# Moving the attention's buffers and the FFN's inner parts by 64 bytes, to multiples of 128

## What was changed

One buffer of 64 bytes a partition is allocated ahead of the attention's buffers and the FFN's inner ones. It is never read or written. `den` (1024 bytes), `keys` and `rows` (32768 bytes each) come first and are not moved, nor are `w_all` and the other buffers of the row stage. Behind them, `v_hi`, `v_lo`, `slot_p`, `pT`, `q_buf`, `x_in` and `wq`, and in the same memory later `w_lo_rest`, `gelu`, `gate`, `h_hi[1]`, `h_hi[2]`, `h_lo[1]`, `h_lo[2]`, `z2T` and `y_out`, all move up by 64 bytes: from 64 bytes past a multiple of 128 to a multiple of 128. The small buffers behind `wq` move too. `ident`, `x1`, `xb`, `z1`, `o_in`, `o_tmp` and `o_sum` stay where they were.

```diff
@@ -127,6 +127,7 @@
         self.o_tmp = sb("o_tmp", [P, 2 * P], FP32)
         self.o_sum = sb("o_sum", [P, 2 * P], FP32)
         self.v_unscale = sb("v_unscale", [P, 1], FP32)
+        sb("align", [P, 16], FP32)
 
         self.y_ps = ctx.enter_context(nc.psum_tensor("y_ps", [P, 4, P], FP32))
         self.x1_ps = ctx.enter_context(nc.psum_tensor("x1_ps", [P, BT], FP32))
```

## What the kernel has to compute

```python
x = hidden_states                                   # (32, 256, 128)
q = x @ Wq.T + bq
scores = einsum('bshd,hmd->bshm', q, memory_keys) / sqrt(128)       # 4096 slots
mem_out = einsum('bshm,hmd->bshd', softmax(scores), memory_values)
x = layernorm(x + mem_out @ Wo.T + bo)
h = silu((x @ w1.T) * s1) * ((x @ w2.T) * s2)       # 128 -> 512
h = gelu((h @ h1.T) * s_h1)                         # 512 -> 512
h = gelu((h @ h2.T) * s_h2)                         # 512 -> 512
x = layernorm(x + (h @ w3.T) * s3)                  # 512 -> 128
```

## Baseline

| | before |
|---|---|
| median of 3 runs | 1117.59 us |
| the profiled execution | 1117.46 us |
| its span | 1115.5 us |
| PE busy | 1079.3 us (97%) |
| PE weight loads busy | 770.6 us (69%) |
| DVE busy | 972.2 us (87%) |
| ACT busy | 903.1 us (81%) |
| POOL busy | 643.0 us (58%) |
| granted TensorE clock | 0.996 |

### Its profile

How to read it: one execution, slowest core, us unless ns; L and a number is a source line. 1 busy time by engine, 2 the same in 40 slices (tenths; PEclk the granted TensorE clock), 3 DMA queues, 4 the chain that set the end, 5 groups by cost and what they waited for, 6 DMA issues and landing times.

```text
span 1115.5 us, 20017 instructions
## 1 busy us (share of the span) xinstructions
PE 1079.3 (97%) x5324; PEld 770.6 (69%) x5324; DVE 972.2 (87%) x1806; ACT 903.1 (81%) x1609; POOL 643.0 (58%) x617
## 2 busy tenths in 40 slices
PE   6899999999999999999999999979999999999996
PEld 5666666666666666666666666646888888888875
DVE  6999999999999999999999899897888887888884
ACT  6787788878887888888878878788788888888883
POOL 0487888888888888888888888760211211121111
PEclk9999999999999999999999999999999999999998
DMA  6879888988988889888888998891010010011000
GB/s 202 203 185 212 198 201 210 209 200 202 209 203 206 203 207 210 200 202 209 206 203 204 212 200 188 193 255 55 12 46 28 28 56 28 28 35 50 11 13 27
DMA packets 83957, 165.89 MB, mean 149 GB/s; under 512 B 19664, under 2 KB 47824, under 8 KB 83792
## 3 DMA queue, kind: packets, MB, share of 16 engines
q1 hardware_dynamic: 71536, 154.29, 58.7%
q10 hardware_dynamic: 12384, 11.16, 3.5%
HBM read 22.76 MB, written 8.39 MB: 28 GB/s over the span
## 4 chain that ended last, share of the span: by engine, by line
PE 42%; SPq 13%; issue 11%; POOL 10%; ACT 10%; DMA 6%; DVE 5%; ACTq 1%; POOLq 0%; DVEq 0%
PE ring L1090 13%; SPq L380 12%; PE ring L1091 12%; POOL pT L549 10%; DMA slot_p<-rows 6%; ACT rows L629 5%; ACT pT L638 4%; PE o_ps L1017 2%; PE s_ps L1045 2%; PE s_ps L1043 2%; PE s_ps L1044 2%; PE o_ps L1020 2%; PE o_ps L1022 2%; DVE rows L795 2%; DVE rows L828 1%
## 5 line engine op out<-in xcount | busy, mean ns | idle before, releaser
L549 POOL TENSOR_TENSOR pT<-slot_p,pT 128x512 f16<-128x512 f32 x482 | 546.0, 1167 | 124.4 <-ACT pT L638 124.3
L638 ACT ACTIVATE pT<-slot_p 128x512 f16<-128x512 f32 x512 | 296.5, 617 | 73.8 <-DMA slot_p<-rows 68.6
L828 DVE TENSOR_SCALAR_CACHE_REDUCE rows<-s_ps 128x1024 f32<-128x1024 f32 x256 | 309.4, 1209 | 40.5 <-DMA slot_p<-rows 19.9
L795 DVE STREAM_TRANSPOSE rows<-rows 128x1024 f32<-128x1024 f32 x256 | 316.9, 1239 | 5.9 <-issue 4.1
L629 ACT ACTIVATE rows<-rows,bias 128x1024 f32<-128x1024 f32 x256 | 291.6, 1139 | 6.4 <-DVE bias L836 5.9
L1043 PE MATMUL s_ps<-keys,q_buf 128*128 128x512 f32 x512 | 249.2, 487 | 6.8 <-DVE rows L828 3.5
L1017 PE MATMUL o_ps<-pT,v_hi 128*128 128x512 f16 x512 | 197.4, 385 | 13.3 <-POOL pT L549 6.6
L1045 PE MATMUL s_ps<-keys,q_buf 128*128 128x512 f32 x512 | 202.4, 395 | 0.0
L1044 PE MATMUL s_ps<-keys,q_buf 128*128 128x512 f32 x512 | 201.1, 393 | 0.0
L1020 PE MATMUL o_ps<-pT,v_lo 128*128 128x256 f16 x1024 | 196.1, 273 | 0.0
L1022 PE MATMUL o_ps<-pT,v_hi 128*128 128x512 f16 x512 | 194.6, 380 | 0.0
(11 more groups left out here) (110 smaller groups left out, 1329.2 us busy)
## 6 DMA issues: line engine op xcount, KB each, us to landing
slot_p<-rows SPq DMA_DIRECT2D x1024, 128.0 KB, 3.0
x_in<-in_x SPq DMA_DIRECT2D x16, 256.0 KB, 3.4
x_in<-in_xT ACTq DMA_DIRECT2D x30, 128.0 KB, 3.3
out<-y_out SPq DMA_DIRECT2D x15, 256.0 KB, 2.4
o_scratch<-o_sum ACTq DMA_DIRECT2D x29, 128.0 KB, 2.7
o_in<-o_scratch SPq DMA_DIRECT2D x14, 256.0 KB, 3.1
z<-in_w_all ACTq DMA_DIRECT2D x25, 113.0 KB, 2.7
rows<-in_w_all SPq DMA_DIRECT2D x1, 2816.0 KB, 12.1
```

The lines of the kernel that those rows point to most:

```text
L549: nc.gpsimd.tensor_tensor(halves(s % RING, 1), slots_first(pp, s), halves(s % RING, 0), ALU.subtract).then_inc(split, 1)
L638: nc.scalar.activation(halves(s % RING, 0), slots_first(pp, s), ACT.Copy).then_inc(highed, 1)
L795: nc.vector.transpose(row_piece(tile, k), row_piece(tile, k)).then_inc(turned, 1)
L828: nc.vector.tensor_scalar(row_piece(tile, k), s_ps[:, j % 2, :], 1.0, None, ALU.mult, ALU.max, accum_out=part_max[:, tile, k:k + 1]).then_ ...
```

## Measured

The kernel needs nearly the same time, 0.46% less.

The kernel after the change took 1112.09 us (median of six runs, 1110.87 to 1112.77) beside 1117.08 us for the kernel before, measured next to it. The ratio is 0.9954, with a 95% interval of 0.9941 to 0.9967: 5.0 us, or 0.46%, are gone.

A forecast was written before the change was run, and what follows sets the result against it. The prediction took TensorE to bound the kernel in both parts, attention and FFN. From 1117.6 us it took 3 us for the FFN and 1.5 for the attention: 1113 us, range 1106 to 1118.5.

The forecast's parts named there:

- the FFN's term: FFN: matmuls whose moving operand is h_hi or h_lo get faster; 3 us off the kernel.
- 640 FFN matmuls gain 5 ns, 3 us: FFN: about 640 matmuls go from the 233 ns of h_hi and h_lo towards the 228 of keys; 3 us in all.
- If the offset is the cause: FFN: condition that h_hi and h_lo lying 64 bytes off a multiple of 128 makes their matmuls 5 ns slower.
- 0 to 3 ns each: Attention: 2048 products with pT and v and 1536 with q_buf as weights may gain this; 1.5 us booked.
- The bound of 10 us: Attention: upper end of the 0 to 10 us that products with pT and v and with q_buf may gain.
- Whatever the shift does to the DMA's landing is off the path: Attention: faster exchanges into the slots can bring at most 6.6 us, PE's waits on POOL's low parts.
- Elementwise rows show no effect: FFN: subtraction writing h_lo from gelu takes 686 ns, the same with output in keys 688 ns; no effect of the offset.
- The way to a slower kernel: Buffers share phase with keys and rows, engines meet in memory; 1024 f16 matmuls lose 3 ns each, 1120.5 us; slower 0.10.

## Afterwards

### Why the prediction came out right, and which of its steps did not

The forecast was 1113 us, 4.6 less than before, and the kernel took 1112.09, 5.0 less than the kernel before beside it. That the sum came so close is in part luck: the FFN's term had its size from the trace but not its reason, and the attention's was a pick near the low end of 0 to 10 us.

**The main cause.** In the FFN a float32 matmul of 512 columns takes some 5 ns more when its moving operand's start address differs from its stationary operand's modulo 256 bytes. The residue of an address is its remainder modulo 256. Before the change h_hi and h_lo, the moving operands of the FFN's inner layers, had the residue 64 and the weights in w_all 128; the change brought h to 128. With h_hi, h_lo and what lies behind them moved alone the kernel gained 3.8 us (1114.33 beside 1118.11), and the FFN, taken from the first to the last transpose of z2T (14 of its 16 blocks), went from 300.8 to 297.7 us. With all buffers moved by 128 bytes more, relations kept, the gain stayed (1111.28 beside 1117.38). With w_all and the small buffers behind it moved away by 64 bytes and h left in its new place it was gone (1117.31 beside 1117.38). With nothing moved, but three quarters of the reads of h started 192 bytes earlier, at the residue of w_all (a kernel for timing alone, as its products belong to other tokens), the FFN took 299.1 us: 1.7 of the 2.4 us that these reads' share would be. Started 64 bytes earlier instead, at residue 0 and so still off w_all, the same reads gave 0.7 us (300.1). So the relation of the two addresses is shown to count; what happens inside the chip, and why the reads alone don't bring the whole, is open.

**"640 FFN matmuls gain 5 ns, 3 us."** The size was right. The pace went from 233 to 228 ns and the FFN shortened by 2.9 us between these transposes, 3.2 from its first to its last product with h. It could be read off the trace before, since the same instruction ran at both paces there.

**"If the offset is the cause."** The reason behind the size was wrong. The prediction took the offset of the moving operand from a multiple of 128 as the suspect. Moved by 192 bytes in the place of 64, h also lay on a multiple of 128, and the FFN took 300.5 us after 300.8: no gain. And the reads of the keys, moved 64 bytes down in the attention, cost about 1 us and not the 6.7 that 5 ns for each of 1344 matmuls would give. What separated the fast stretch from the slow one was the relation to the weights.

**The attention, "0 to 3 ns each", of which 1.5 us was booked.** Its share was 1.8 us (1116.32 beside 1118.11 with the attention's buffers alone, interval 0.9 to 2.9). The bound of 10 us was rounded down (3584 matmuls at 3 ns are 10.8). But the share isn't the sum of small gains that was named. The float16 products with pT and v did not get faster, 387 ns after 385. With q as stationary operand the interval between two of a step's three score products fell, from 235 to 231 ns in even steps, and rose, from 227 to 228, in odd ones, so that the scores' intervals hold 0.01 us less per frame of 22.4. There keys and q came to the same residue too, and it brought next to nothing. With q_buf, x_in and wq alone moved these intervals did get shorter, by 5 ns in each pair of steps, an estimated 1.2 us in 256 pairs; but that kernel's ten executions gained nothing clear of noise (ratio 0.9996, interval 0.9986 to 1.0005). So what brought the attention's share, and why the relation counts less there than in the FFN, stays open.

**"Whatever the shift does to the DMA's landing is off the path."** This step is in doubt. The prediction bounded it by 6.6 us of waits for GpSimd's low parts, read from the matmuls. Most of these waits stand with the weight loads instead. Before, and after:

```profile
L1017 PEld LDWEIGHTS o_ps<-pT,v_hi 128*128 128x128 f16 x512 | 49.3, 96 | 100.0 <-issue 46.8 <-POOL pT L549 37.9 <-POOL pT L568 9.5
```

```profile
L1018 PEld LDWEIGHTS o_ps<-pT,v_hi 128*128 128x128 f16 x512 | 49.5, 97 | 98.1 <-issue 50.7 <-POOL pT L550 33.9 <-POOL pT L569 8.5
```

The part put down to the low parts fell from 37.9 to 33.9 us, but the part for which the profile shows no cause ("issue") rose from 46.8 to 50.7, and the whole fell by 1.9. The exchange is what feeds GpSimd, and it lands in 2.8 us in the median after 3.0. Of the kernel before, of the kernel after, and of the one with all moved by 128 bytes more, the DMA queue's share of the span:

```profile
q1 hardware_dynamic: 71536, 154.29, 58.7%
```

```profile
q1 hardware_dynamic: 71536, 154.29, 58.6%
```

```profile
q1 hardware_dynamic: 71536, 154.29, 57.7%
```

All eleven kernels part by the slots' residue in both numbers: in the six with the slots at 64 the weight loads waited 37.0 to 39.5 us for the low parts and the queue's share was 58.7 to 59.1%; in the five with the slots at 128 or 0, 30.2 to 35.4 us and 57.7 to 58.6%. The ends of the attention don't part so cleanly: 758.2 to 760.9 us in the six, with q_buf, x_in and wq alone moved the earliest, and 757.0 to 759.0 in the five. That is a correlation. None moved the slots alone, so it is not shown that the exchange brings the attention's share.

The Trainium skill, in "DMA: Bandwidth & Descriptors", section "How a descriptor splits into AXI transactions", says that a transaction has to start at a 256-byte boundary, so that a descriptor that does not start there costs beats for bytes it doesn't use. The trace agrees in direction where `rows`, from which the exchange reads, and the slots both lie at residue 0: the share is lowest there, 57.7%, and between 58.0 and 59.1% in all others. The change itself brought the slots from 64 to 128, and neither is such a boundary, so this doesn't explain what the change did.

**"Elementwise rows show no effect."** Right: 689 ns after 686 for the subtraction that writes h_lo.

**The way to a slower kernel,** buffers in the same phase meeting in the memory, was not what happened: no group of matmuls grew by more than 2 ns, and in the FFN the same phase modulo 256 is the fast one. (1024 matmuls at 3 ns would give 1120.7, not 1120.5.)

### What to carry to other kernels

Where one matmul instruction runs at two paces in a trace, compare the start addresses of both operands in the compiled program, the base of the memory included, and look at their difference and not only at each by itself. For long rows of float32 matmuls try to bring moving and stationary buffers to the same residue modulo 256 bytes; here that cost 64 bytes and gave 5 ns on each interval of 233 in the FFN, though hardly anything in the scores. Since one small buffer ahead of the others changes all relations behind it, a kernel that got slower by half a per cent from an unrelated allocation may show this.

### What the runs showed of the hardware that was not expected

- In the FFN the pace of back-to-back float32 matmuls of 512 columns depends on the relation of their operands' addresses modulo 256 bytes. Residues of moving and stationary operand, and mean ns for h_hi and h_lo matmuls: 64 and 128, 403 and 394; 128 and 128, 396 and 390; 0 and 0, 397 and 390; 0 and 128, 402 and 393; 128 and 192, 401 and 397 (there the row stage's small buffers had moved too). A relation modulo 512 isn't needed: after the change h lies 256 bytes off w_all modulo 512, keys 0 bytes off, and both run at 228 ns.
- In the FFN the weight loads take 188 ns each, and the matmuls still start every 228 ns: TensorE loads weights while it streams a moving operand. The Trainium skill, in "SBUF — State Buffer", section "Who interferes with whom", gives TensorE two independent read ports, one for each. Here the two are not without effect on each other: weights moved by 64 bytes, with the row stage's small buffers, slowed the low products that stream unmoved keys from 390 to 397 ns, as a mean of one. Whether they meet in the memory or elsewhere no run here can tell.
- The float16 matmuls showed nothing of it, 385 and 387 ns, though all their operands moved by the same 64 bytes; their relation to one another was the same before and after, so no run here tests it for float16.
